# Elu of five heads in one pass, with x added by two accumulating transfers

## The edit

Heads 0 to 4 take Elu as max(exp(min(att, 0)) - 1, att) in one VectorE pass, written to `z`; x is then added to `z` by two transfers (one a half, 480 KB each) that GpSimd issues with an add. `z` moves from the place of `vn` to that of `near`, behind `y`, so the Elu pass waits for the last mask. The load of x in the middle of the kernel (six transfers) is replaced by two of 288 KB for heads 5 to 7, issued after the last mask. Heads 5 and 6 keep their two passes. ScalarE makes the exponentials of both early halves before those of the late ones, and the early statistics of a half are taken behind the late ones, after the accumulating transfer of that half.

```diff
@@ -156,8 +156,10 @@
             places = flat.rearrange("p (m h f) -> p m h f", h=H, f=F1)
-            att, z, ey = (places[:, :, i, 0:F].rearrange("p (j h) f -> p j h f", j=J) for i in range(3))
-            y = near[:].rearrange("p m n -> p (m n)").bitcast(f32)[:, 0:J * D].rearrange("p (j c) -> p j c", j=J)
+            att, ey = (places[:, :, i, 0:F].rearrange("p (j h) f -> p j h f", j=J) for i in range(2))
+            near_place = near[:].rearrange("p m n -> p (m n)").bitcast(f32)
+            y = near_place[:, 0:J * D].rearrange("p (j c) -> p j c", j=J)
+            z = near_place[:, J * D:2 * J * D].rearrange("p (j h f) -> p j h f", j=J, h=H)
@@ -202,7 +204,8 @@
             att_ready, min_ready, exp_ready = sem("att_ready"), sem("min_ready"), sem("exp_ready")
-            own_loaded, early_pos, early_z = sem("own_loaded"), sem("early_pos"), sem("early_z")
+            own_loaded, early_elu = sem("own_loaded"), sem("early_elu")
+            early_z = [sem("early_z0"), sem("early_z1")]
             late_pos, late_z = sem("late_pos"), sem("late_z")
@@ -336,13 +339,13 @@
                         load_row((u + 1) // UPH)
-                    if u == 3 * UPH + 3:
-                        sp.wait_ge(masks_used, 2 * GROUPS)
-                        for j in range(J):
-                            sp.dma_start(z[:, j], x_own[j * P:(j + 1) * P, :].rearrange("p (h f) -> p h f", f=F)).then_inc(own_loaded, 16)
                     if is_spilled(u):
                 hints["sp"] = sp.mark_branch_hint_location()
+                sp.wait_ge(pos_ready, STEPS)
+                for at in AT:
+                    sp.dma_start(z[:, at, LATE.start:H, :].rearrange("p j h f -> p j (h f)"),
+                                 row_tiles(x_own)[:, at, LATE.start * F:D]).then_inc(own_loaded, 16)
                 for half, at in enumerate(AT):
@@ -382,6 +385,10 @@
                 for half, at in enumerate(AT):
+                    pool.wait_ge(early_elu, half + 1)
+                    pool.dma_start(z[:, at, EARLY, :].rearrange("p j h f -> p j (h f)"), row_tiles(x_own)[:, at, 0:EARLY.stop * F],
+                                   accum_op=ALU.add).then_inc(early_z[half], 16)
+                for half, at in enumerate(AT):
                     pool.wait_ge(eps_added, half + 1)
@@ -452,7 +459,7 @@
-                    done = 2 * half + (heads == LATE) + 1
+                    done = 2 * (heads == LATE) + half + 1
                     act.wait_ge(att_ready, heads.stop)
@@ -516,9 +523,9 @@
                 hints["act"] = act.mark_branch_hint_location()
-                for half in range(2):
-                    take_exp(half, EARLY)
-                    take_exp(half, LATE)
+                for heads in (EARLY, LATE):
+                    for half in range(2):
+                        take_exp(half, heads)
                 last_take_exp(0)
@@ -677,32 +684,38 @@
-                def parts_of(half, heads):
-
-                    return [(j, heads) for j in ROW_HALVES[half]] if heads == EARLY else [(AT[half], h) for h in range(heads.start, heads.stop)]
-
-                def add_pos(half, heads):
+                def early_elu_of(half):
                     if half == 0:
-                        dve.wait_ge(att_ready, heads.stop)
-                        dve.wait_ge(own_loaded, 16 * J)
-                    for at in parts_of(half, heads):
-                        last = nc.vector.scalar_tensor_tensor(out=z[:, at[0], at[1], :], in0=att[:, at[0], at[1], :], scalar=0.0,
-                                                              in1=z[:, at[0], at[1], :], op0=ALU.max, op1=ALU.add)
-                    last.then_inc(early_pos if heads == EARLY else late_pos, 1)
-
-                def add_exp(half, heads):
-
-                    dve.wait_ge(early_pos if heads == EARLY else late_pos, half + 1)
-                    dve.wait_ge(exp_ready, 2 * half + (heads == LATE) + 1)
-                    for at in parts_of(half, heads):
-                        last = nc.vector.scalar_tensor_tensor(out=z[:, at[0], at[1], :], in0=ey[:, at[0], at[1], :], scalar=-1.0,
-                                                              in1=z[:, at[0], at[1], :], op0=ALU.add, op1=ALU.add)
-                    last.then_inc(early_z if heads == EARLY else late_z, 1)
+                        dve.wait_ge(pos_ready, STEPS)
+                        dve.wait_ge(att_ready, EARLY.stop)
+                    dve.wait_ge(exp_ready, half + 1)
+                    for j in ROW_HALVES[half]:
+                        last = nc.vector.scalar_tensor_tensor(out=z[:, j, EARLY, :], in0=ey[:, j, EARLY, :], scalar=-1.0,
+                                                              in1=att[:, j, EARLY, :], op0=ALU.add, op1=ALU.max)
+                    last.then_inc(early_elu, 1)
+
+                def add_pos(half):
+
+                    dve.wait_ge(att_ready, LATE.stop)
+                    dve.wait_ge(own_loaded, 32)
+                    for h in range(LATE.start, LATE.stop):
+                        last = nc.vector.scalar_tensor_tensor(out=z[:, AT[half], h, :], in0=att[:, AT[half], h, :], scalar=0.0,
+                                                              in1=z[:, AT[half], h, :], op0=ALU.max, op1=ALU.add)
+                    last.then_inc(late_pos, 1)
+
+                def add_exp(half):
+
+                    dve.wait_ge(late_pos, half + 1)
+                    dve.wait_ge(exp_ready, 2 + half + 1)
+                    for h in range(LATE.start, LATE.stop):
+                        last = nc.vector.scalar_tensor_tensor(out=z[:, AT[half], h, :], in0=ey[:, AT[half], h, :], scalar=-1.0,
+                                                              in1=z[:, AT[half], h, :], op0=ALU.add, op1=ALU.add)
+                    last.then_inc(late_z, 1)
-                    dve.wait_ge(early_z, half + 1)
+                    dve.wait_ge(early_z[half], 16)
                     for j in ROW_HALVES[half]:
@@ -738,6 +751,7 @@
                         nc.vector.bn_stats(stats[:, j, 1, :], z[:, j, LATE.start:H, :])
+                    take_stats(half)
                     dve.drain()
@@ -874,19 +888,15 @@
                 hints["dve"] = dve.mark_branch_hint_location()
-                add_pos(0, EARLY)
-                add_exp(0, EARLY)
-                add_pos(0, LATE)
-                add_exp(0, LATE)
-                take_stats(0)
+                early_elu_of(0)
+                early_elu_of(1)
+                add_pos(0)
+                add_exp(0)
                 last_att_of(0)
-                add_pos(1, EARLY)
+                add_pos(1)
                 last_z_of(0)
-                add_exp(1, EARLY)
+                add_exp(1)
                 store_ready(0)
-                add_pos(1, LATE)
-                add_exp(1, LATE)
-                take_stats(1)
                 last_att_of(1)
@@ -1218,7 +1228,7 @@
-    nc = bacc.Bacc("TRN2", target_bir_lowering=False, num_devices=1, dynamic_dma_scratch_size=1024)
+    nc = bacc.Bacc("TRN2", target_bir_lowering=False, num_devices=1, dynamic_dma_scratch_size=2048)
```

## What the kernel has to compute

```python
h = jnp.einsum('ni,hif->hnf', x, W)                    # 8 heads, 64 features each
s1 = jnp.einsum('hnf,hf->hn', h, a1)
s2 = jnp.einsum('hnf,hf->hn', h, a2)
scores = leaky_relu(s1[:, :, None] + s2[:, None, :], negative_slope=0.2)
scores = jnp.where(adj[None] > 0, scores, -9e15)
att = softmax(scores, axis=-1)
out = jnp.einsum('hnm,hmf->hnf', att, h)
out = jnp.transpose(out, (1, 0, 2)).reshape(N, 8 * 64)
return layernorm(x + elu(out), axis=-1)                # x is (6144, 512), adj (6144, 6144)
```

## Baseline

| | before |
|---|---|
| time, median of 3 runs | 449.34 us (449.09 to 450.26) |
| profiled execution, its own time | 446.39 us |
| its span, slowest core | 444.6 us (all cores 441.4 to 444.6) |
| busy: PE, DVE, ACT, POOL | 405.7, 416.6, 348.8, 26.1 us |
| granted TensorE clock, mean by core | 0.971 to 0.979 |

### Profiler output for the unedited kernel

One profiled execution on the slowest core, in us unless ns is written; L12 is line 12 of the kernel. 1 busy time (PEld: TensorE's weight loads), 2 busy tenths in 40 slices (PEclk: granted clock), 3 DMA queues, 4 the chain that ended last, 5 costly groups with the idle time before them and its releaser, 6 DMA issues. The chain is left out here.

```text
span 444.6 us, 13434 instructions; the slowest of 8 cores (441.4 to 444.6 us)
## 1 busy us (share of the span) xinstructions
PE 405.7 (91%) x5570; PEld 331.0 (74%) x5570; DVE 416.6 (94%) x718; ACT 348.8 (78%) x522; POOL 26.1 (6%) x33
## 2 busy tenths in 40 slices
PE   2979999999999969999999999999999999999920
PEld 0435444444444669999999999999999999999910
DVE  3988999899997989999999999999999999999993
ACT  4154544678876559999999999999999999999721
POOL 0000000000000000020020020011011011003000
PEclk9969999999999998999999999999999999999975
DMA  7958899989995452311271211202202202100012
GB/s 209 310 158 233 267 312 305 294 268 311 307 319 151 158 100 58 62 27 25 62 155 40 61 20 33 63 8 44 62 6 47 62 2 51 26 3 2 3 71 76
DMA packets 47825, 53.04 MB, mean 119 GB/s; under 512 B 32992, under 2 KB 33040, under 8 KB 47760
## 3 DMA queue, kind: packets, MB, share of 16 engines
q1 hardware_dynamic: 47760, 52.13, 41.4%
HBM read 44.14 MB, written 7.99 MB: 117 GB/s over the span
## 5 line engine op out<-in xcount | busy, mean ns | idle before, releaser
L440 ACT ACTIVATE sign<-s_b,s2p 128x768 int8<-128x768 f32 x294 | 250.0, 920 | 5.4 <-DVE pos L603 5.3
L961 PE MATMUL psum<-ring,pos 128*128 128x130 f16 x2304 | 163.8, 220 | 7.6 <-issue 4.0
L961 PE MATMUL psum<-vn,neg 128*128 128x130 f16 x2304 | 162.5, 220 | 0.0
L961 PEld LDWEIGHTS psum<-ring,pos 128*128 128x128 fp8e4 x2304 | 139.9, 97 | 10.0 <-issue 9.2
L927 PE MATMUL psum<-w_hl,ring 128*128 128x512 f16 x576 | 135.7, 388 | 8.6 <-ACT w_hl L476 8.5
L961 PEld LDWEIGHTS psum<-vn,neg 128*128 128x128 fp8e4 x2304 | 138.8, 98 | 0.0
L927 PEld LDWEIGHTS psum<-w_hl,ring 128*128 128x128 f16 x576 | 54.0, 99 | 70.1 <-ACT ring L402 8.5
L603 DVE SCALAR_TENSOR_TENSOR pos<-sign,near 128x768 uint32<-128x768 uint32 x96 | 91.3, 951 | 0.7 <-ACT sign L440 0.7
L422 ACT ACTIVATE vn<-big 128x520 f16<-128x520 f32 x48 | 31.0, 646 | 37.6 <-DVE big L566 37.6
L584 DVE TENSOR_SCALAR sign<-s_b,s2p 128x768 uint8<-128x768 f32 x90 | 55.6, 618 | 0.0
L616 DVE TENSOR_SCALAR neg<-pos 128x1536 uint32<-128x1536 uint32 x46 | 43.8, 952 | 0.1
(11 more groups left out here) (76 smaller groups left out, 161.2 us busy)
## 6 DMA issues: line engine op xcount, KB each, us to landing
vn<-in_x_c SPq DMA_DIRECT2D x24, 512.0 KB, 7.5
work<-in_adj_t SPq DMA_DIRECT2D x20, 384.0 KB, 7.1
adj_more<-in_adj_t SPq DMA_DIRECT2D x18, 384.0 KB, 8.1
weighed_rows<-big SPq DMA_DIRECT2D x24, 260.0 KB, 7.2
big<-weighed_rows SPq DMA_DIRECT2D x24, 260.0 KB, 4.2
s_b<-in_adj_t SPq DMA_DIRECT2D x10, 384.0 KB, 7.8
s_b<-s_rows SPq DMA_DIRECT2D x8, 384.0 KB, 4.3
vn<-in_x_own SPq DMA_DIRECT2D x6, 256.0 KB, 5.7
```

The lines of the kernel that those rows point to most:

```text
L440: last = nc.scalar.activation(sign[:, s % SIGNS, t, :], s1_b[:, h % 2, :], ACT.Sign, bias=s2p[:, 0, g * G + t, h:h + 1])
L961: last = nc.tensor.matmul(acc_of(h, j, side), mask[:, s % RING, t, j * P:(j + 1) * P].bitcast(f8), values, start=first and j == rows[0], s ...
```

## On the chip

The edit hardly moved the run time (-0.28%).

The changed kernel takes 447.9 us against 449.1 us for the kernel before (medians of 20 runs each, on the same chip). The ratio is 0.9972 with a 95% interval of 0.9961 to 0.9983: by it 1.26 us less, between 0.76 and 1.75 us. One of the 20 executions of each kernel was in a slower state (480.88 and 472.44 us) and is not in the ratio.

The account below looks back on a forecast made before the run. The prediction took VectorE's nearly gapless chain after the last mask to bound the kernel: 2.6 us freed, less waits and delay of 0.5, 0.9, 0.3 and 0.1 us, sums to -0.8 us. It named 448.7 us, range 447.6 to 451.8.

Parts of the forecast that it names:

- same: Outcome for the whole kernel's time, given a chance of 0.50, against faster 0.24 and slower 0.26.
- The forecast's own sum: Change in time from the tail's terms: -2.6 + 0.5 + 0.9 + 0.3 + 0.1 = -0.8 us.
- The single pass: VectorE's chain after the last mask: six operations on 320 elements instead of twelve, freeing 2.6 us.
- The place of the bottleneck: Time is decided in the last 28 us, where VectorE's chain sets the end; up to the last mask its work is unchanged.
- The wait for the second exponential: Second half's early pass: ScalarE's exponential ends near 418.0 us, VectorE is free at 417.5, so it waits 0.5 us.
- The wait for GpSimd's power: In the tail, the power is covered by less VectorE work, so 0.3 us of waiting comes back.
- the first pass: VectorE's first pass in the tail, claimed to start 0.1 us later than before.
- The load of x for heads 5 to 7: Two 288 KB transfers after the last mask land near 420.3 us, VectorE free at 419.4: a wait of 0.9 us.
- A step on the way: First gather in the tail starts about 0.5 us behind the 421.06 us of before; gain shows only in the second half.
- that they only move: Early statistics, 1.27 us a half, stay on VectorE's chain and only move behind the late ones.
- The strongest way to a slower kernel: The 480 KB accumulating transfer, wanted by 426.3 us, takes 13 us; early statistics wait 4.3 us, time 452.8 us; slower 0.26.

## Review

### Why the prediction held in its range, and which terms it missed

The forecast was 448.7 us, a gain of 0.6 us on the 449.34 us measured then, in a range of 447.6 to 451.8 us, with "same" as the likeliest outcome. Measured were 447.9 us against 449.1 us, ratio 0.9972, a gain of 1.26 us (0.76 to 1.75). The forecast's own sum was -0.8 us; why the time that it names takes off only 0.6 us was not said.

**Main cause.** In the tail, from the end of the last mask to the end of VectorE's last copy, VectorE's chain sets the end. The single pass takes six operations of 0.43 us, 2.6 us, off that chain, and two new waits give 0.9 us back. On five of the eight cores the tail went from 24.08 to 22.38 us, which is -2.6 + 0.56 + 0.36 within 0.02 us; each of these terms holds only to about 0.3 us, as smaller differences cancel. With the two passes put back (and with them an early load of that x in place of the adding transfers), and everything else left as changed, the tail was 24.33 us on all cores and the time 0.45 us above that of the kernel before: the whole gain hangs on those six operations.

**The place of the bottleneck was right.** The forecast put the whole effect behind the last mask. With x of heads 5 to 7 loaded in the middle of the kernel again, by six smaller transfers, the gain stayed (ratio 0.9965) and lay in the tail (22.34 to 22.36 us on all cores), so it does not come from the transfers taken out there.

**The wait for the second exponential was right**: 0.5 us forecast, 0.56 us measured. With the old order on ScalarE it was 1.55 us, the tail 0.97 us longer, and nothing was left of the gain in time (ratio 0.9999).

**The wait for GpSimd's power was right**: 0.3 us forecast, 0.36 us measured. One late pass of 0.77 us no longer covers a power of 0.91 us and its hand-over. Two small terms were off: the first pass, forecast to start 0.1 us later, started 0.02 us later, and a gap of 0.28 us ahead of the second half's exponential pass, which went with the change, was in no term.

**The load of x for heads 5 to 7 was the mis-sized term.** The forecast was a wait of 0.9 us on every core, because a 256 KB load and a 260 KB one had taken 5.7 and 4.2 us in the median. VectorE asked for this x about 4.1 us after the mask, as forecast (4.2 us). But the two transfers of 288 KB landed 2.8 to 3.5 us after their issue on six cores, and those cores did not wait at all, though by little: the second load was there 3.8 to 4.0 us after the mask, 0.1 to 0.3 us before it was wanted. On the other two the slower one took 4.4 and 4.9 us, and they waited 0.8 and 1.2 us. So the medians of loads issued earlier in the kernel, the slower of them six in a row, were too long for two loads issued in the tail. Why two cores needed longer stays open; the adding transfers are not the reason, as without them two cores waited as well, 0.4 and 0.5 us. The term was 0 on most cores, and the tail gained 1.7 us instead of 0.8. On cores that do wait it is lost again: 22.38 us became 23.24 and 23.72 us.

**That the time fell into the range is in part luck.** The load was priced 0.9 us too dear on most cores, and 0.4 us that was in no term came at the very end (see below). The time gained 1.26 us where the best tails gained 1.7 us; the waits on two cores and those 0.4 us would account for it, but no run tells them apart.

**A step on the way was wrong with it**: that the first gather would begin 0.5 us later than before, and the gain show in the second half alone. The forecast's own terms, 0.1 + 0.5 + 0.9 us less the 1.2 us of statistics that move behind it, make 0.3 us, and without the load's wait it is earlier than before. It began 0.62 us earlier on the cores without a load wait (5.28 against 5.90 us after the mask). At the second gather the lead was 2.9 us, of which the early statistics, now behind it, took back 1.2 us; that they only move, and are no gain and no loss in the sum, was right.

**The strongest way to a slower kernel was named rightly and came within a few tenths of a microsecond of its edge.** It was that the transfer adding x into the early heads comes too late for their statistics; it was priced at 13 us and 452.8 us in all, a time above the stated range. The forecast let this transfer be as late as 8.7 us after its start. VectorE in fact asked 7.1 us after it, in good part because the wait of 0.9 us for the load had fallen away, and the first transfer landed 6.7 to 7.4 us after its issue: in time on seven cores, 0.2 us late on one, whose tail was 22.68 us. Without the transfers (x of these heads left out of the output) the tail was 22.35 us, so they cost 0.03 us where they are in time. The second half has far more room: its statistics start at 434.78 us for a transfer issued at 421.60 us. In the Trainium skill, "DMA: Bandwidth & Descriptors", the section "Anatomy of one DMA — SWDGE (gpsimd) path" fits a transfer started by GpSimd as 2.0 us plus its bytes at 436 GB/s; an estimate by that page is 3.1 us for 480 KB. The adding transfers here took 6.7 to 8.9 us, so for them the measurement decides; no run here has a plain transfer started by GpSimd.

**What stays open**: from VectorE's last copy to the end of the span the cores took 4.87 us on average before (4.3 to 5.4 by core), and 5.30 us in the changed kernel (4.8 to 6.0) and about as much in four variants of it, each with one part of the change undone. It is one execution each, the stores land as fast as before, and its cause was not tried.

### What to carry to other kernels

Where one engine's chain fills the tail, an operation taken off it counts in full, but count with it the waits that its work used to cover: here 0.9 of 2.6 us came back as waits for ScalarE and GpSimd, and with 1 us more of the first kind, by the old order on ScalarE, nothing of the gain in time was left (ratio 0.9999). An addition can be given to a transfer if other work of the chain fits between its start and its first reader; leave room for the slowest core, since here the margin was 0.1 to 0.4 us and one core in eight missed it. Price a transfer by its spread over the cores, not by one median from another stretch of the kernel, and a load that needs a place freed only by the last step is better fetched early into another one: with x of heads 5 to 7 loaded in the middle of the kernel, no core waited, though the time (ratio 0.9965) can't be told from that of the changed kernel (0.9972).

### What the runs showed of the hardware that was not expected

A transfer of 480 KB that adds into the memory on the chip took 6.7 to 8.9 us from issue to landing, while a plain store of 768 KB took 3.5 to 4.3 us. The DMA answer of the changed kernel on core 7, from 415 us to the end of the span at 445.0 us in 40 slices of 0.75 us (GB/s in each):

```profile
GB/s 0 21 0 0 131 305 306 19 0 26 56 190 206 180 43 172 206 178 31 11 0 0 159 383 381 93 0 0 0 0 0 74 386 378 198 32 0 0 11 11
```

The two late loads reach 306 GB/s and the two stores 383 and 386 GB/s; the adding transfers, slices 10 to 20, reach 206 GB/s. The first moves little in its first 2 us after the issue at 419.75 us, and the two stretches of traffic, with 43 GB/s between them, suggest that the second's bytes come behind the first's. GpSimd is itself busy for 1.57 and 1.28 us with issuing them. In the Trainium skill, "Perfetto Trace Analysis", the section "DMA Instruction — SWDGE (GPSIMD)" says that the end of such an instruction in a profile is the end of writing its descriptors and not of the transfer. The trace agrees: the instruction ended after 1.57 us, and core 6's statistics were released 7.39 us after its start.
